# An attention and feed-forward block on eight cores: new layouts for the attention features, and the linear layer's bias entering PSUM by a matmul

## What was changed

The layout of the features changes: columns are (row of the batch, batch) with the batch innermost, so that an expert's 128 columns are contiguous and a transposed group is copied from PSUM straight into it, once; the separate tile `cTt` and its second copies go. `q` is loaded in another order and the attention weights are transposed two tiles at once, without zero blocks, so that `attend` has four products of 64 rows and 64 columns where it had two of 128 by 128. The maximum of a batch is found from one transpose of `m` in place of four, and masking and subtraction of the maximum are done by accumulating matmuls in PSUM; `sum_rows` makes q2c already transposed, with 128-wide products. `b_l` is no longer added to `xe` on POOL: `later` holds it in row 0 with zeros below, and `lin_b` multiplies ones by it, 256 columns wide, as the first product of each bank. `qT` comes in four transfers instead of two. ScalarE starts with a one-element activation of Exp, and one of Gelu comes ahead of the last `copy_c2q`. There are 16 calls' worth of `warm_up` products where there were 35. The expert stage is as before. The diff, cut:

```diff
+    sizes = (("x", P * NT * D), ("qT", D * NT * P), ("first", P * A_COLS), ("later", P * B_COLS), ("q", P * NT * D),
...
         def by_expert(feature, g):
...
+            return feature[:].rearrange("p r (g t h) -> p g t h r", g=NG, t=TILES)[:, g]
         def from_rows(ps):
...
+            return ps.rearrange("p t (h r) -> p t h r", h=2)
+        def by_batch(feature, b0, b1):
+            return feature[:, :, b0:b1]
+        def q2c_of(b0, b1):
+            return q2c[:].rearrange("p t h -> p (t h)")[:, b0:b1].unsqueeze(1).to_broadcast([D, T, b1 - b0])
+        def expert(feature, e):
+            return feature[:, e * J:(e + 1) * J, :].rearrange("p j b -> p (j b)")
...
+            def load_qT(g):
+                sp.dma_start(qT[:, toks(g)], piece("qT", g, GT)).then_inc(qT_in[g], 16)
+            for g in range(NG):
+                sp.dma_start(x[:, tiles(g), :].rearrange("p t d -> p (t d)"), piece("x", g, TILES * D)).then_inc(x_in[g], 16)
             sp.dma_start(first[:], piece("first", 0, A_COLS)).then_inc(first_in, 16)
...
+            for g in range(NG):
+                load_qT(g)
             sp.dma_start(later[:], piece("later", 0, B_COLS)).then_inc(later_in, 16)
...
+            sp.dma_start(q[:].rearrange("p g h d -> p (g h d)"), piece("q", 0, NT * D)).then_inc(q_in, 16)
...
+            def scale_q(g):
+                if g == 2:
+                    pool.wait_ge(first_in, 16)
+                nc.gpsimd.tensor_scalar(qcT[:, toks(g)], qT[:, toks(g)], first[:, A_WCQ:A_WCQ + 1], first[:, A_WC:A_WC + 1],
+                                        ALU.mult, ALU.add)._wait_ge(qT_in[g], 16).then_inc(qc_ready[g], 1)
+            def c_by_q2c(n):
+                pool.wait_ge(ct_copied, 2 * n + 2)
+                b0, b1 = n * NT, (n + 1) * NT
+                nc.gpsimd.tensor_tensor(by_batch(c_q2cT, b0, b1), by_batch(cT, b0, b1), q2c_of(b0, b1),
+                                        ALU.mult)._wait_ge(q2c_ready, n + 1).then_inc(c_q2c_ready[n], 1)
...
+            nc.gpsimd.memset(ones[:], 1.0).then_inc(ones_ready, 1)
+            nc.gpsimd.memset(mhalf[:], -0.5).then_inc(mhalf_ready, 1)
+            nc.gpsimd.affine_select(ident, ones[:], [[-1, P]], ALU.is_equal, 0.0, base=0,
+                                    channel_multiplier=1)._wait_ge(ones_ready, 1).then_inc(ident_ready, 1)
+            pool.wait_ge(mhalf_ready, 1)
             power(0)
             power(1)
             power(2)
+            scale_q(2)
             power(3)
-            scale_q(1)
-            copy_c(1)
-            weights(0)
-            weights(1)
-            weights(3)
-            add_bl(0)
-            add_bl(1)
+            scale_q(3)
             c_by_q2c(0)
-            c_by_q2c(2)
-            add_bl(2)
...
+            def enter(function):
+                nc.scalar.activation(scrap[:], ones[:, 0:1], function)._wait_ge(ones_ready, 1)
+            def scale_q(g):
+                if g == 0:
+                    act.wait_ge(first_in, 16)
+                nc.scalar.activation(qcT[:, toks(g)], qT[:, toks(g)], ACT.Identity, bias=first[:, A_WC:A_WC + 1],
+                                     scale=first[:, A_WCQ:A_WCQ + 1])._wait_ge(qT_in[g], 16).then_inc(qc_ready[g], 1)
             def copy_c(g):
...
+                nc.scalar.activation(by_expert(cT, g), from_rows(psT[g % 2][:, 0:GT].rearrange("p (t k) -> p t k", t=TILES)), ACT.Copy)._wait_ge(ct_done, g + 1).then_inc(ct_copied, 1)
...
             def exp_rows(n):
...
+                nc.scalar.activation(bw[:, half(n), :].rearrange("p t h -> p (t h)"), Q_m[n],
+                                     ACT.Exp)._wait_ge(msub_done, n + 1).then_inc(bw_ready, 1)
...
             def copy_c2q(g):
...
+                nc.scalar.activation(by_expert(c2qT, g), from_rows(bank67[:, :, 0:P]), ACT.Copy)._wait_ge(c2q_done, g + 1).then_inc(c2q_copied, 1)
...
+            enter(ACT.Exp)
             scale_q(0)
-            copy_ct(0)
-            copy_ct(1)
+            copy_c(0)
+            scale_q(1)
+            copy_c(1)
             exp_scores(0)
-            copy_ct(2)
+            copy_c(2)
             exp_scores(1)
-            copy_ct(3)
-            copy_c(2)
             copy_c(3)
+            copy_a(0)
             exp_scores(2)
-            copy_a(0)
             exp_rows(0)
-            exp_scores(3)
             copy_a(1)
             copy_c2q(0)
+            exp_scores(3)
+            copy_c2q(1)
             copy_a(2)
+            copy_a(3)
+            copy_c2q(2)
             exp_rows(1)
-            copy_a(3)
-            copy_c2q(1)
-            copy_c2q(2)
+            enter(ACT.Gelu_apprx_tanh)
             copy_c2q(3)
...
+            def weights(g):
+                nc.vector.tensor_tensor(a[:, tiles(g), :], e_sm[:, tiles(g), :], invden[:, tiles(g)].unsqueeze(2).to_broadcast([P, TILES, T]),
+                                        ALU.mult)._wait_ge(invden_done, g + 1).then_inc(a_ready, 1)
...
+            def batch_max(n):
+                nc.vector.reduce_max(nbmax[:, n, :], Q_mT[n].rearrange("t (h k) -> t h k", h=2), AX_X,
+                                     negate=True)._wait_ge(mt_done, n + 1).then_inc(nbmax_done, 1)
+            def spread_max(n):
+                if n == 0:
+                    dve.wait_ge(ident_ready, 1)
+                nc.vector.tensor_tensor(spread[:, n, :, :, :], identity[0:HT, 0:HT].unsqueeze(1).unsqueeze(3).to_broadcast([HT, 2, HT, 2]),
+                                        nbmax[:, n, :].unsqueeze(2).unsqueeze(3).to_broadcast([HT, 2, HT, 2]),
+                                        ALU.mult)._wait_ge(nbmax_done, n + 1).then_inc(spread_ready, 1)
             def reciprocal_rows(n):
...
+                nc.vector.reciprocal(rbden[:, n, :], Q_den[n])._wait_ge(q2_done, n + 1).then_inc(rbden_done, 1)
             def scale_rows(n):
...
+                nc.vector.tensor_tensor(q2c[:, half(n), :].rearrange("p t h -> p (t h)"), Q_rows[n], rbden[:, n, :],
+                                        ALU.mult)._wait_ge(rbden_done, n + 1).then_inc(q2c_ready, 1)
...
-                nc.vector.tensor_tensor(x2[:, e, :], z, xb[:, e, :], ALU.add).then_inc(x2_ready, 1)
+                if k == 0:
+                    dve.wait_ge(xe_in, 16)
+                nc.vector.tensor_tensor(x2[:, e, :], z, xe[:, e, :], ALU.add)._wait_ge(z_done, p + 1).then_inc(x2_ready, 1)
...
+            def transpose_m(n):
+                if n == 1:
+                    pe.wait_ge(ct_copied, NG - 1)
+                nc.tensor.transpose(Q_mT[n], m[:, half(n)], ident)._wait_ge(m_ready, n + 1).then_inc(mt_done, 1)
+            def mask_rows(n):
+                pe.wait_ge(nbmax_done, n + 1)
+                nc.tensor.matmul(Q_wide[n], ident, first[:, A_MASK:A_MASK + 2].unsqueeze(1).to_broadcast([P, P // 2, 2]),
+                                 start=True, stop=False, skip_group_check=True)
+                nc.tensor.matmul(Q_wide[n], ident, m[:, half(n)].unsqueeze(1).unsqueeze(3).to_broadcast([P, P // (2 * HT), HT, 2]),
+                                 start=False, stop=False, skip_group_check=True)
+            def sub_max(n):
+                for b in range(2):
+                    last = nc.tensor.matmul(Q_m[n][b * T:(b + 1) * T], ones[0:HT, 0:T], spread[:, n, b, :, :].rearrange("k t h -> k (t h)"),
+                                            start=False, stop=True, skip_group_check=True)
+                    if b == 0:
+                        last._wait_ge(spread_ready, n + 1)
+                last.then_inc(msub_done, 1)
+            def sum_rows(n):
+                nc.tensor.matmul(Q_den_wide[n], ones[:], bw[:, half(n), :].rearrange("p t h -> p (t h)").unsqueeze(1).to_broadcast([P, P // (2 * HT), 2 * HT]), start=True,
+                                 stop=True)._wait_ge(bw_ready, n + 1)
                 for t in range(HT):
...
+                    last = nc.tensor.matmul(psQ[n][:, 2 * P + 2 * t:3 * P + 2 * t], c[:, n * HT + t, :],
+                                            bw[:, n * HT + t, :].unsqueeze(1).to_broadcast([P, P // 2, 2]), start=True, stop=True)
                 last.then_inc(q2_done, 1)
...
             def transpose_a(g):
...
                 if g > 0:
...
+                if g == 0:
+                    pe.wait_ge(q_in, 16)
+                else:
+                    pe.wait_ge(c2q_copied, g)
+                for b in range(2):
+                    for t in range(TILES):
+                        k = slice(t * T, (t + 1) * T)
+                        last = nc.tensor.matmul(psC2[t][:, b * T:(b + 1) * T], q[k, g, b, :],
+                                                aT[k, g, b * T:(b + 1) * T], start=True, stop=True)
+                        if t == 0 and b == 0:
+                            last._wait_ge(at_copied, g + 1)
...
+                    last = nc.tensor.matmul(psZ[p][:, i * D:(i + 1) * D], expert(feature, 2 * p + i),
+                                            later[:, B_WL + n * D:B_WL + (n + 1) * D], start=False,
```

(136 more changed lines are left out.)

308 lines of the change are left out of this document (85 added, 223 removed).

## What the kernel has to compute

```python
c = layernorm(x); q = ctx
s = (c @ w_c + b_c)[:, :, None] + (q @ w_q + b_q)[:, None, :] + einsum('bcd,bqd,d->bcq', c, q, w_cq) + b_cq
a = softmax(s, axis=2)
c2q = einsum('bcq,bqd->bcd', a, q)
b_att = softmax(max(s, axis=2), axis=1)
q2c = einsum('bc,bcd->bd', b_att, c)[:, None, :]
x = x + concatenate([c, c2q, c * c2q, c * q2c], -1) @ W_l.T + b_l
# 8 experts; expert e owns rows 8e .. 8e+7 of each batch
xn = layernorm(x).reshape(B, 8, 8, D)
h = gelu(einsum('becd,edf->becf', xn, W1) + b1)      # F = 512
out = x + (einsum('becf,efd->becd', h, W2) + b2).reshape(B, 64, D)
```

## Where the time went without the edit

| what | value |
|---|---|
| time, median of 3 runs | 49.71 us (49.70 to 49.99) |
| profiled execution, its own time | 49.79 us |
| its span, slowest core | 48.2 us |
| granted TensorE clock, mean | 1.00 |
| PE busy | 43.3 us (90%) |
| DVE busy | 29.5 us (61%) |
| ACT busy | 17.8 us (37%) |
| POOL busy | 17.3 us (36%) |
| DMA queue's packets | 7.69 MB, 51.7% of 16 engines' span |
| TensorE's share of the chain that ended last | 71% |

### Profiler output for the unedited kernel

The page is one execution under the profiler, slowest core; times in us unless marked ns, Lnnn a source line. Parts: engine busy times, 40 slices in busy tenths (PEclk is TensorE's granted clock), DMA queues, the critical chain, the costliest instruction groups (busy, mean ns, idle before and its releaser), DMA issues.

```text
span 48.2 us, 1200 instructions; the slowest of 8 cores (47.2 to 48.2 us)
## 1 busy us (share of the span) xinstructions
PE 43.3 (90%) x376; PEld 39.7 (82%) x376; DVE 29.5 (61%) x116; ACT 17.8 (37%) x48; POOL 17.3 (36%) x32
## 2 busy tenths in 40 slices
PE   0899999696999999999999999989999999999900
PEld 0899999495878597987789998889999999999900
DVE  0006999201881956969983898999987268834220
ACT  0000000695569669344300002259893317650000
POOL 2300477833050400696092347589492000000000
PEclk9999999999999999999999999999999999999999
DMA  0168789998999799998998500000000300003311
GB/s 0 26 205 166 71 197 275 262 288 296 327 265 265 306 415 408 415 378 259 316 350 279 204 10 0 0 0 0 0 0 0 122 0 0 0 0 109 107 56 54
DMA packets 3460, 7.75 MB, mean 161 GB/s; under 512 B 512, under 2 KB 1664, under 8 KB 3456
## 3 DMA queue, kind: packets, MB, share of 16 engines
q1 hardware_dynamic: 3456, 7.69, 51.7%
HBM read 7.16 MB, written 0.52 MB: 160 GB/s over the span
## 4 chain that ended last, share of the span: by engine, by line
PE 71%; DMA 11%; ACT 5%; SPq 4%; issue 2%; DVE 1%; DVEq 0%; ACTq 0%
PE bank L714 16%; PE bank L776 16%; PE bank L788 15%; DMA qT_sb<-all 11%; PE bank L630 5%; PE bank L708 4%; SPq L204 3%; PE bank L659 3%; ACT L314 3%; PE bank L671 2%; PE bank L760 2%; PE bank L694 2%; ACT qcT L314 2%; PE bank L681 2%; PE bank L649 2%
## 5 line engine op out<-in xcount | busy, mean ns | idle before, releaser
L630 PE MATMUL bank<-ones 128*128 128x128 f32 x70 | 11.1, 316 | 1.4 <-POOL ones L238 1.4
L630 PEld LDWEIGHTS bank<-ones 128*128 128x128 f32 x70 | 10.1, 227 | 1.6 <-issue 1.4
L776 PE MATMUL bank<-x2nT,w_sb 128*128 128x128 f32 x64 | 7.8, 277 | 0.0
L776 PEld LDWEIGHTS bank<-x2nT,w_sb 128*128 128x128 f32 x64 | 7.4, 192 | 0.4 <-issue 0.2
L788 PE MATMUL bank<-w_sb,h 128*128 128x128 f32 x64 | 7.6, 275 | 0.0
L788 PEld LDWEIGHTS bank<-w_sb,h 128*128 128x128 f32 x64 | 7.4, 192 | 0.0
L523 DVE TENSOR_TENSOR hb<-bank,later_sb 128x512 f32<-128x512 f32 x8 | 5.4, 684 | 1.4 <-PE bank L776 1.4
L348 ACT ACTIVATE h<-hb 128x512 f32<-128x512 f32 x8 | 4.9, 629 | 2.3 <-DVE hb L523 2.3
L344 ACT ACTIVATE x2nT<-bank 128x256 f32<-128x256 f32 (+1 forms) x5 | 1.7, 342 | 9.4 <-PE bank L760 9.4
L252 POOL TENSOR_TENSOR rstd<-veps,mhalf 128x2 f32<-128x2 f32 (+1 forms) x5 | 3.3, 655 | 4.1 <-DVE veps L502 4.1
L314 ACT ACT_TABLE_LOAD x1 | 1.3, 1283 | 8.8 <-DMA qT_sb<-all 8.8
(11 more groups left out here) (65 smaller groups left out, 68.3 us busy)
## 6 DMA issues: line engine op xcount, KB each, us to landing
w_sb<-all SPq DMA_DIRECT2D x8, 512.0 KB, 14.2
x_sb<-all SPq DMA_DIRECT2D x4, 128.0 KB, 3.2
qT_sb<-all SPq DMA_DIRECT2D x2, 256.0 KB, 5.3
q_sb<-all SPq DMA_DIRECT2D x1, 512.0 KB, 7.5
xe_sb<-all SPq DMA_DIRECT2D x1, 512.0 KB, 8.9
b_sb<-all SPq DMA_DIRECT2D x1, 512.0 KB, 12.4
out<-y SPq DMA_DIRECT2D x3, 128.0 KB, 1.9
later_sb<-all SPq DMA_DIRECT2D x1, 336.0 KB, 6.1
```

Of the source, the lines that this page charges most:

```text
L630: nc.tensor.matmul(psW, ones[:], ones[:], start=True, stop=True)
L776: last = nc.tensor.matmul(psH[e % 3][:, f * P:(f + 1) * P], w[:, e, 0, f * P:(f + 1) * P], x2nT[:, e, :], start=True, stop=True)
```

## Expected

TensorE was taken as the bound from the first scores to the end. 49.7 us less 2.8 us for the earlier start plus 1.4 us for the stretch to the first expert gave 48.3 us, range 46.9 to 49.7 us.

## Measured

Slower: a run takes 1.4% more time than it did.

The changed kernel took 50.37 us (median of 4 runs, 50.28 to 50.55) against 49.70 us beside it: ratio 1.0135, 95% interval 1.0099 to 1.0171. It is slower by 0.67 us.

What follows compares the result with a forecast made beforehand.

Steps and rivals of the forecast that it cites:

- what bounds the kernel: Whole kernel: TensorE bounds it from its first scores to the end; before that, transfers, a table load and scaling.
- the start: Up to the last scores: quarter loads, quarter scaling and early Exp end them at about 14.4 us, gaining 2.8 us.
- a chain over four engines: From the first scores at about 9.1 us: scores, maximum, exp, weights, transpose, less a queue than a chain.
- the stretch to the first expert: Last scores to first expert: 13.65 us of products plus 0.7 us of waits, 14.35 us, 1.4 us more.
- The waits of 0.7 us: Before the first expert: allowance for the last c_by_c2q behind the q2c products on VectorE, 0.7 us.
- the experts: Expert stage, after the stretch to the first expert: stays as it is, no change in time.
- the tail: Stores at the end of the kernel: stay as they are, no change in time.
- The named danger: First 9 us or scores' chain: lower clock or stride-16 copies and loads, about 50.3 us; slower by over 1%, 0.13.

Runs made afterwards that it cites:

- the swap alone: On POOL, power(3) put ahead of scale_q(2) in the changed kernel, nothing else; ratio 1.0200 (1.0145 to 1.0254) to the kernel before.

## Looking back

### Why the prediction was wrong

The prediction said 48.3 us, faster; the kernel took 50.37 us against 49.70, slower by 1.35%. Three terms of its sum failed: a start that was to give 2.8 us and gave 1.83, a stretch to the first expert that was to cost 1.4 us and cost 2.07, and a tail behind the last product that was put at nothing and cost 0.78 us on the slowest core.

**The main cause of the outcome.** TensorE's list behind the first scores grew by about as much as its start moved forward, so that next to nothing was gained, and a late end on some cores came on top. From the last transposes of the normalised rows c to the last result every core takes 34.7 us where it took 31.9 (means of eight cores), and these transposes begin 2.9 us earlier. The largest single part is the bias by matmul: four products of 256 columns took 0.63, 0.63, 0.43 and 0.43 us, 2.12 us together. With them taken out and b_l added on GpSimd this way took 33.4 us, 1.3 us less; the last result came 0.92 us earlier (mean of eight cores, 44.48 against 45.40 us), and the ratio to the kernel before fell from 1.0135 to 0.9954 (interval 0.9896 to 1.0012). The other 1.4 us of growth were not taken out in any run; in the trace attend and the products that sum the rows take longer, and those that mask the rows are new. The second cause lies behind the last result: a 16 KB block of instructions is fetched beside the last stores on some cores. With that fetch moved away by 64 waits that are always met, the ratio was 1.0068. Since 1.0068 is still slower, the fetch alone is not the cause.

**Right: what bounds the kernel, and the signs.** TensorE was said to be the bound from the first scores on, the last scores to come earlier, and the stretch from them to the first expert to get longer. All three hold: 15.34 us in place of 17.17, and 15.04 us in place of 12.97, TensorE busy for 15.03 of them. The next bound is near: with the bias products out TensorE waited 0.77 us for ScalarE where the first of them had stood.

**Wrong in size: the start.** A gain of 2.8 us was forecast, 1.83 us came. The last scores were to end at 14.4 us, with the way to them called less a queue than a chain over four engines. It was a queue: on core 4, where no transfer held anything, TensorE ran its list back to back from its first product and ended the last scores at 14.87 us. That is half of the missing 0.94 us. The other half, on the slowest core, is another engine's order: GpSimd's list has the power for the last two tiles behind the scaling of qT's third quarter, so that a transfer landing at 8.81 us set the rstd (9.43 to 10.13 us), c (until 10.99) and the transposes (11.04), where they began at 10.54 us on core 4. The list was in the diff.

**Wrong in size: the stretch to the first expert.** 1.4 us more was forecast, 2.07 us came. The terms: lin_b 2.12 us for 1.8, since two of the four took 0.63 us and only two (0.43 us) what was forecast for each; attend 3 times 0.59 us for 0.45; sum_rows twice 1.31 us for 1.1. These three are 1.16 us. The waits of 0.7 us that were allowed for did not come. The two errors partly cancelled, by luck.

**Left out: the experts.** They were said to stay as they are, and took 0.52 us less (15.30 us from the first expert to the last result, where it was 15.82).

**Left out: the tail.** The prediction said that the stores stay as they are. On the slowest core the end came 2.99 us after the begin of the last addition, 0.78 us later than the 2.21 us of the kernel before. In every run the slowest of eight cores counts, so it is enough that one core is hit; in three profiled kernels without added waits it was 7 cores of 24. The terms together: 0.97 us of start, 0.67 us of stretch, 0.78 us of tail, less 0.52 us of experts, are the 1.9 us between the forecast change of the span (1.4 us less) and the measured one (0.5 us more).

**The named danger.** The strongest way to the slower side was said to be a lower clock from fewer filling products, or slow strided copies; then about 50.3 us. The time came out there, the reason is another. The granted clock read 1.00. ScalarE's copy of a transposed group, with a stride of 16 elements, did take 0.60 us where it had been 0.38, but behind the last transposes of c the chain holds no such copy, and no run takes the stride out: what it cost is not shown.

The Trainium skill, "TensorE: Matmul & The Clock Gate", section "LDWEIGHTS (loading the stationary operand)", says that the time of a weight load goes by its columns, not its rows. The trace agrees. The weight loads of the changed kernel's attend (first line) and scores (busy, mean ns):

```profile
L651 PEld LDWEIGHTS bank<-aT,q_sb 64*128 64x128 f32 x32 | 2.1, 186 | 0.9 <-issue 0.7
...
L600 PEld LDWEIGHTS bank<-qcT,cT 128*64 128x64 f32 x32 | 2.1, 202 | 0.4 <-issue 0.2
```

A load of 64 rows by 128 columns took 186 ns where one of 128 by 128 took 191 before. The second line is the strided one: the load for the scores took 202 ns where it had been 136, and the last two groups of scores 0.42 and 0.59 us where they had been 0.38. Halving the rows and columns of attend's products did not halve them: eight instructions with 64 columns each took 0.59 us, where eight with 128 columns took 0.89 and the four that attend had before took 0.45.

The Trainium skill, "Runtime: NRT & Kernel Launch", section "Instruction fetch mechanics", says that instructions are refilled in 16 KiB blocks over a DMA queue that the sequencer drives itself, and that crossing a block boundary is mostly hidden. The trace agrees on the blocks: three packets of 16,384 bytes a core, the third of which moved to 41.4 us or earlier when TensorE's list was made longer. For TensorE the cost is hidden in this trace: it was busy for 15.19 of the 15.30 us in which the third block came. It is not hidden for a store beside it: an issue took up to 1.14 us instead of 0.33, and a landing up to 3.5 us instead of 1.9.

### What to carry to other kernels

When TensorE is busy without a gap, a bias by matmul is paid there: price it by its columns, and find out first whether GpSimd or VectorE has the time for free. Price a smaller product by a measured one of its kind: half the columns did not halve it here. End the sum at the end of the span, and follow each term of the start through the order of calls on every engine: a cheap operation behind one that waits for a transfer takes over its wait. When the last store of some cores is late, look for a block of instructions in the same microsecond.

### What the runs showed that was not expected

The place of the third fetch varied over the cores of one execution by up to 6.5 us (38.77 to 45.28 us) in the changed kernel, where it was within 1.6 us before. That is not explained here. In the changed kernel the end was late where the block began 0.4 to 0.5 us ahead of the last y (45.28 and 44.80 us, with the last y at 45.68 and 45.32) and not where it began 1.3 to 1.4 us ahead (43.87 with 45.17, 43.99 with 45.41). With the swap alone a lead of 1.3 us went both ways: 2.61 us to the end on one core, 2.24 on another.

Waits that are always met are not free. Two ahead of each product of the linear layer and 24 others made the way from the transposes of c to the last y 1.2 us longer (mean of eight cores). One ahead of each of these products and of the wide ones that sum the rows, and six ahead of each bias product, cost nothing: 34.65 us against 34.66. With four ahead of each bias product instead of six, and one ahead of each first-layer product of four experts besides, it was 34.88 us. Among the first products of ones they did more: 0.34 us an instruction with six waits ahead of each product, 0.23 with four, where the changed kernel's cores had 0.18 to 0.22.
